# Causal keys zeroed after the exponential on GpSimd, size-8 heads rotated with a row shuffle, and a new stage plan, in a four-layer attention kernel

### Which function is being tuned?

```python
def _apply_rope(x, cos, sin):                  # HD = 8, d2 = 4
    x1, x2 = (x[..., :d2], x[..., d2:])
    return jnp.concatenate([x1 * c - x2 * s, x2 * c + x1 * s], axis=-1)

def _attn(q, k, v, causal):
    s = jnp.einsum('blhd,bmhd->bhlm', q, k)
    if causal:
        s = jnp.where(mask, s, -jnp.inf)       # mask: lower triangle
    p = jax.nn.softmax(s, axis=-1)
    return jnp.einsum('bhlm,bmhd->blhd', p, v)

h = _ln(x, ln1_g, ln1_b)
q, k, v = h @ sa_wq + sa_bq, h @ sa_wk + sa_bk, h @ sa_wv + sa_bv   # 16 heads of 8
a = _attn(_apply_rope(q * scale), _apply_rope(k), v, causal=True)
x = x + (a @ sa_wo + sa_bo)
h = _ln(x, ln2_g, ln2_b)                       # then the same with keys from the context, not causal
...
x + (jax.nn.gelu(h @ fc1_w + fc1_b) @ fc2_w + fc2_b)
```

### Which lines change?

1. In the causal attention's transposed scores the four matmuls that added the causal matrix are gone. ScalarE takes the exponential of unmasked scores, and GpSimd then writes 0 over the probabilities of later keys, with one `affine_select` over 128x1024 elements for each half of the heads. `PV` waits for GpSimd. The row maxima in stage `S` still add the matrix.
2. The keys and queries of attentions 1 and 2 are projected once, not also by weights with each head's halves exchanged (`R1s`, `R1c`). VectorE shuffles the rows of the product with the sines, which is one more instruction on 128x128 (or 128x77) elements in each of four places, and subtracts.
3. `START` and `TAKES` are new throughout: `PERIOD` is 70 in place of 73, and every stage is at another time. `var`, `rstd` and `square` get a second column for normalization 0.

```diff
-PERIOD = 73.0
+PERIOD = 70.0
...
-    ("ST", 0): dict(PE=42.65, ACT=45.62), ("PV", 0): dict(PE=48.62, DVE=52.44), ("out", 0): dict(PE=54.06, DVE=56.78),
...
-    ("up", 0): dict(PE=62.51, ACT=63.82), ("down", 0): dict(PE=65.47, DVE=66.83),
...
-    ("ST", 1): dict(PE=91.62, ACT=93.05), ("PV", 1): dict(PE=95.56, DVE=97.77), ("out", 1): dict(PE=99.29, DVE=99.87),
...
-    ("ST", 2): dict(PE=113.20, ACT=114.01), ("PV", 2): dict(PE=116.21, DVE=118.40),
...
-    ("up", 1): dict(PE=128.64, ACT=129.89), ("down", 1): dict(PE=134.90, DVE=137.36),
...
-    ("nm", 3): dict(DVE=156.96, PE=157.71, ACT=158.61), ("ST", 3): dict(PE=162.37, ACT=163.46),
...
-    ("apply", 7): dict(DVE=184.32, PE=187.19, ACT=188.57), ("up", 2): dict(PE=190.82, ACT=193.17, DVE=196.77),
...
-    ("ST", 4): dict(PE=216.54, ACT=218.48), ("PV", 4): dict(PE=220.68, DVE=224.74),
...
-    ("nm", 5): dict(DVE=269.64, PE=270.19, ACT=270.47), ("ST", 5): dict(PE=271.55, ACT=274.42),
...
-    ("up", 3): dict(PE=296.28, ACT=297.39), ("down", 3): dict(PE=301.64, DVE=302.86),
...
+    ("ST", 0): dict(PE=61.51, ACT=62.37), ("PV", 0): dict(PE=65.07, DVE=67.34), ("out", 0): dict(PE=68.84, DVE=69.48),
...
+    ("up", 0): dict(PE=75.15, ACT=76.68), ("down", 0): dict(PE=78.33, DVE=79.60),
...
+    ("ST", 1): dict(PE=99.36, ACT=101.18, POOL=103.79), ("PV", 1): dict(PE=111.39, DVE=113.92),
...
+    ("nm", 2): dict(DVE=131.91, PE=132.88, ACT=137.80), ("ST", 2): dict(PE=138.23, ACT=139.09),
...
+    ("apply", 5): dict(DVE=154.54, PE=154.89, ACT=155.97), ("up", 1): dict(PE=158.15, ACT=161.00),
...
+    ("ST", 3): dict(PE=191.76, ACT=193.21), ("PV", 3): dict(PE=197.80, DVE=201.98),
...
+    ("up", 2): dict(PE=220.26, ACT=223.41, DVE=228.17), ("down", 2): dict(PE=230.23, DVE=232.88),
...
+    ("nm", 4): dict(DVE=247.38, PE=249.03, ACT=249.91), ("ST", 4): dict(PE=251.35, ACT=253.40),
...
+    ("ST", 5): dict(PE=289.34, ACT=290.36), ("PV", 5): dict(PE=292.71, DVE=295.04),
...
+    ("apply", 9): dict(DVE=301.98, PE=302.62, ACT=302.98), ("up", 3): dict(PE=304.04, ACT=305.33),
...
-    ("ST", 1): dict(PE=0.66, ACT=2.05), ("PV", 1): dict(PE=2.03, DVE=1.35), ("out", 1): dict(PE=0.37, DVE=0.30),
...
+    ("ST", 1): dict(PE=0.71, ACT=2.05, POOL=4.40), ("PV", 1): dict(PE=2.08, DVE=1.35),
...
                 if a < 3:
-                    W, R = (W0, W1s, W1c)[a], (None, R1s, R1c)[a]
-                    mm = pe.matmul(at_bank(c, f"k{a}", nk), W[:, 1, :], src_k, start=True, stop=True)
-                    if a:
-                        mm = pe.matmul(at_bank(c, f"k{a}", nk, 128), R[:, 1, :], src_k, start=True, stop=True)
-                    mm.then_inc(filled(c, f"k{a}"), 1)
+                    W = (W0, W1s, W1c)[a]
+                    pe.matmul(at_bank(c, f"k{a}", nk), W[:, 1, :], src_k, start=True,
+                              stop=True).then_inc(filled(c, f"k{a}"), 1)
...
-                bs = biases(c, a) if ATT[a]["bias"] != "keys" else []
+                bs = biases(c, a) if ATT[a]["bias"] == "mask" else []
...
-                    pe.wait_ge(probs_ready[c], now.nth("probs_ready", (a, 1)))
+                    if ATT[a]["bias"] == "causal":
+                        pe.wait_ge(causal_ready[c], now.nth("causal_ready", 1))
+                    else:
+                        pe.wait_ge(probs_ready[c], now.nth("probs_ready", (a, 1)))
...
+                if st[0] == "ST":
+
+                    for u in range(2):
+                        pool.wait_ge(probs_ready[c], now.nth("probs_ready", (n, u)))
+                        pool.tensor_tensor(t.after_wait[:, u:u + 1], minus_half[:, :], minus_half[:, :], ALU.add)
+                        half = t.probs[:, 1024 * u:1024 * u + 1024].rearrange("k (h q) -> k h q", q=S)
+                        pool.affine_select(half, half, [[0, 8], [1, S]], ALU.is_ge, zero, base=0,
+                                           channel_multiplier=-1).then_inc(causal_ready[c], 1)
+                    return
...
-                    dve.scalar_tensor_tensor(t.qT[:, 0:128], bank(c, name)[:, 0:128], col(bias), turned("cos8"),
-                                             ALU.add, ALU.mult).then_inc(q_read[c], 1)
-                    dve.scalar_tensor_tensor(t.q_tmp[:, 0:128], bank(c, name)[:, 128:256], col(bias, True),
-                                             turned("sin8"), ALU.add, ALU.mult).then_inc(q_read[c], 1)
+                    dst, rot = t.qT[:, 0:128], t.q_tmp[:, 0:128]
+                    dve.scalar_tensor_tensor(rot, bank(c, name)[:, 0:128], col(bias), turned("sin8"), ALU.add,
+                                             ALU.mult).then_inc(q_read[c], 1)
+                    dve.wait_ge(q_read[c], now.nth("q_read", (a, 0)))
+                    dve.scalar_tensor_tensor(dst, bank(c, name)[:, 0:128], col(bias), turned("cos8"), ALU.add,
+                                             ALU.mult).then_inc(q_read[c], 1)
+                    link(dve.stream_shuffle(rot, rot, HALVES_OF_8))
                     dve.wait_ge(q_read[c], now.nth("q_read", (a, 1)))
-                    dve.tensor_tensor(t.qT[:, 0:128], t.qT[:, 0:128], t.q_tmp[:, 0:128],
-                                      ALU.add).then_inc(q_ready[c], 1)
+                    dve.tensor_tensor(dst, dst, rot, ALU.subtract).then_inc(q_ready[c], 1)
```

More of the change, by code:

```diff
@@ new lines @@
+    ("inputs",): dict(DVE=42.64, PE=33.45, ACT=34.56), ("kv", 0): dict(PE=39.92, DVE=43.58, ACT=41.09),
+    ("q", 0): dict(PE=50.69, ACT=52.43), ("S", 0): dict(PE=52.99, DVE=54.58),
+    ("stats", 0): dict(ACT=40.38, POOL=41.69), ("mask",): dict(DVE=61.57),
+    ("nm", 0): dict(DVE=56.48, PE=57.03, ACT=58.49), ("apply", 0): dict(DVE=54.16, PE=67.13, ACT=71.95),
+    ("ST", 0): dict(PE=61.51, ACT=62.37), ("PV", 0): dict(PE=65.07, DVE=67.34), ("out", 0): dict(PE=68.84, DVE=69.48),
+    ("stats", 1): dict(DVE=70.87, POOL=71.60), ("apply", 1): dict(DVE=72.69, PE=73.41, ACT=74.70),
@@ new lines @@
+    ("up", 0): dict(PE=75.15, ACT=76.68), ("down", 0): dict(PE=78.33, DVE=79.60),
+    ("stats", 2): dict(DVE=79.97, POOL=81.18), ("apply", 2): dict(DVE=82.23),
+    ("stats", 3): dict(DVE=82.73, POOL=83.43), ("apply", 3): dict(DVE=84.48, PE=86.83, ACT=87.16),
+    ("q", 1): dict(PE=87.95, DVE=88.54), ("kv", 1): dict(PE=87.93, DVE=88.95, ACT=89.63),
+    ("S", 1): dict(PE=91.15, DVE=93.67), ("nm", 1): dict(DVE=96.34, PE=97.18, ACT=98.06),
+    ("ST", 1): dict(PE=99.36, ACT=101.18, POOL=103.79), ("PV", 1): dict(PE=111.39, DVE=113.92),
@@ new lines @@
+    ("out", 1): dict(PE=116.51, DVE=117.15), ("kv", 2): dict(PE=114.58, DVE=121.17, ACT=115.85),
+    ("stats", 4): dict(DVE=117.69, POOL=119.04), ("apply", 4): dict(DVE=120.61, PE=121.65, ACT=122.00),
+    ("q", 2): dict(PE=122.63, DVE=123.22), ("S", 2): dict(PE=124.66, DVE=127.41),
+    ("nm", 2): dict(DVE=131.91, PE=132.88, ACT=137.80), ("ST", 2): dict(PE=138.23, ACT=139.09),
+    ("PV", 2): dict(PE=143.55, DVE=145.96), ("out", 2): dict(PE=147.75, DVE=148.33),
+    ("kv", 3): dict(PE=155.93, DVE=160.70, ACT=160.25), ("stats", 5): dict(DVE=151.55, POOL=152.90),
@@ new lines @@
+    ("apply", 5): dict(DVE=154.54, PE=154.89, ACT=155.97), ("up", 1): dict(PE=158.15, ACT=161.00),
+    ("down", 1): dict(PE=165.80, DVE=167.63), ("stats", 6): dict(ACT=168.11, POOL=168.76),
+    ("apply", 6): dict(DVE=170.82, PE=171.82, ACT=172.45), ("q", 3): dict(PE=174.09, DVE=177.93),
+    ("S", 3): dict(PE=182.03, DVE=186.39), ("nm", 3): dict(DVE=188.31, PE=189.23, ACT=189.68),
+    ("ST", 3): dict(PE=191.76, ACT=193.21), ("PV", 3): dict(PE=197.80, DVE=201.98),
+    ("oT", 3): dict(PE=204.44, ACT=206.28), ("out", 3): dict(PE=209.26, DVE=213.03),
@@ new lines @@
+    ("stats", 7): dict(ACT=213.48, POOL=214.13), ("apply", 7): dict(DVE=215.54, PE=217.36, ACT=217.69),
+    ("up", 2): dict(PE=220.26, ACT=223.41, DVE=228.17), ("down", 2): dict(PE=230.23, DVE=232.88),
+    ("copyT",): dict(PE=233.89, ACT=234.30), ("q", 4): dict(PE=235.03, DVE=236.57),
+    ("kv", 4): dict(PE=236.61, DVE=238.68, ACT=240.39), ("S", 4): dict(PE=242.36, DVE=244.40),
+    ("nm", 4): dict(DVE=247.38, PE=249.03, ACT=249.91), ("ST", 4): dict(PE=251.35, ACT=253.40),
+    ("PV", 4): dict(PE=256.09, DVE=258.65), ("out", 4): dict(PE=262.95, DVE=264.11),
@@ new lines @@
+    ("kv", 5): dict(PE=263.50, DVE=269.39, ACT=267.24), ("stats", 8): dict(DVE=264.41, POOL=265.11),
+    ("apply", 8): dict(DVE=266.16, PE=266.87, ACT=267.60), ("q", 5): dict(PE=272.19, DVE=275.35),
+    ("S", 5): dict(PE=280.29, DVE=283.12), ("nm", 5): dict(DVE=285.26, PE=285.89, ACT=288.27),
+    ("ST", 5): dict(PE=289.34, ACT=290.36), ("PV", 5): dict(PE=292.71, DVE=295.04),
+    ("out", 5): dict(PE=298.25, DVE=299.55), ("stats", 9): dict(DVE=299.85, POOL=300.69),
+    ("apply", 9): dict(DVE=301.98, PE=302.62, ACT=302.98), ("up", 3): dict(PE=304.04, ACT=305.33),
@@ L83 @@
+    ("down", 3): dict(PE=309.60, DVE=312.63), ("stats", 10): dict(DVE=313.46, POOL=320.83),
+    ("apply", 10): dict(DVE=321.88), ("QK", 0): dict(PE=58.04), ("QK", 1): dict(PE=98.59), ("QK", 2): dict(PE=135.18),
```

(85 more changed lines are left out.)

99 lines of the change are left out of this document (15 added, 84 removed).

### What did one profiled run look like?

The page is one execution under the profiler, slowest core; times in us unless marked ns, Lnnn a source line. Parts: engine busy times, 40 slices in busy tenths (PEclk is TensorE's granted clock), DMA queues, the critical chain, the costliest instruction groups (busy, mean ns, idle before and its releaser), DMA issues.

```text
span 5119.0 us, 174823 instructions
## 1 busy us (share of the span) xinstructions
PE 4412.9 (86%) x65933; PEld 3604.9 (70%) x65933; DVE 3483.0 (68%) x9980; ACT 2081.3 (41%) x3970; POOL 530.6 (10%) x1425
## 2 busy tenths in 40 slices
PE   1788888888888888898898888889888888889885
PEld 1677777777777777777777777777777777777774
DVE  1377667677677767777777766767767776777763
ACT  0234434444444444444444443443444444444441
POOL 0011011011011101101111101101101110110100
PEclk9799999999999999999999999999999999999996
DMA  2000000000000000000000000000000000000000
GB/s 65 3 5 3 9 4 4 8 3 9 3 8 5 3 9 3 9 3 8 5 3 9 3 9 3 3 9 3 9 3 8 5 3 9 3 9 3 3 3 2
DMA packets 65751, 34.98 MB, mean 7 GB/s; under 512 B 35640, under 2 KB 63761, under 8 KB 64913
## 3 DMA queue, kind: packets, MB, share of 16 engines
q1 hardware_dynamic: 64912, 23.29, 2.1%
HBM read 19.07 MB, written 4.19 MB: 5 GB/s over the span
## 4 chain that ended last, share of the span: by engine, by line
PE 61%; issue 15%; DVE 15%; ACT 6%; DVEq 1%; SPq 1%; ACTq 0%; POOL 0%; PEldq 0%; DMA 0%; POOLq 0%
PE pair L742 9%; PE pair L812 7%; PE pair L782 5%; PE pair L872 5%; PE pair L848 5%; PE pair L727 4%; PE pair L908 4%; ACT probs L985 3%; DVE nmax L1265 3%; PE pair L695 3%; PE pair L769 3%; PE pair L776 2%; PE pair L792 2%; PE pair L896 2%; PE pair L750 2%
## 5 line engine op out<-in xcount | busy, mean ns | idle before, releaser
L1265 DVE TENSOR_REDUCE nmax<-pair 128x8 f32<-128x616 f32 (+1 forms) x768 | 686.7, 936 | 301.3 <-PE pair L742 298.3
L985 ACT ACTIVATE probs<-pair 77x1024 f32<-77x1024 f32 (+1 forms) x640 | 617.5, 1016 | 89.6 <-PE pair L792 87.5
L742 PE MATMUL pair<-kT,qT 32*128 32x77 f32 (+1 forms) x9728 | 465.5, 323 | 139.6 <-DVE qT L1294 131.3
L969 ACT ACTIVATE nmT<-pair 128x128 fp32r<-128x128 f32 x384 | 99.2, 276 | 1009.8 <-PE pair L750 1009.6
L742 PEld LDWEIGHTS pair<-kT,qT 32*128 32x128 f32 x9728 | 315.7, 191 | 215.9 <-issue 200.8
L782 PE MATMUL pair<-qT,kT 32*77 32x128 f32 (+1 forms) x10240 | 371.3, 282 | 55.0 <-issue 45.5
L1073 POOL TENSOR_TENSOR rstd<-var,minus_half 128x1 f32<-128x1 f32 x704 | 393.6, 559 | 55.2
L782 PEld LDWEIGHTS pair<-qT,kT 32*77 32x77 f32 (+1 forms) x10240 | 302.8, 162 | 130.1 <-issue 124.1
L1071 POOL TENSOR_TENSOR var<-mv,eps_cols 128x1 f32<-128x1 f32 x512 | 100.4, 196 | 2817.5 <-DVE mv L1319 2817.4
L969 ACT ACTIVATE v<-pair 77x128 f32<-77x128 f32 (+4 forms) x384 | 150.9, 393 | 533.0 <-PE pair L674 533.0
L1302 DVE RECIPROCAL rsum<-pair 128x8 f32<-128x8 f32 x128 | 26.6, 208 | 471.5 <-PE pair L848 471.5
(11 more groups left out here) (198 smaller groups left out, 9282.5 us busy)
## 6 DMA issues: line engine op xcount, KB each, us to landing
x_in<-in_x SPq DMA_DIRECT2D x64, 64.0 KB
out<-y SPq DMA_DIRECT2D x64, 64.0 KB, 1.5
c_in<-in_ctx SPq DMA_DIRECT2D x64, 38.5 KB
mask_in<-in_mask_Bx1xSxS_ff SPq DMA_DIRECT2D x64, 38.5 KB
keys_in<-in_mask_Bx1x1xS_if SPq DMA_DIRECT2D x64, 38.5 KB
key_in<-in_mask_Bx1x1xS_if SPq DMA_DIRECT2D x64, 0.3 KB
W<-in_L_xattn_w_qkv SPq DMA_DIRECT2D x1, 768.0 KB
Wo<-in_L_xattn_Wo SPq DMA_DIRECT2D x1, 512.0 KB
```

The lines of the kernel that those rows point to most:

```text
L742: mm = pe.matmul(dst, qT, kT, start=not bs and s == 0, stop=s == halves - 1, skip_group_check=True)
L969: act.activation(dst, src, ACT.Identity, scale=scale, bias=bias).then_inc(event[c], 1)
L985: act.activation(t.probs[0:nk, 1024 * u:1024 * u + 1024], both_banks(c, name)[0:nk, :], ACT.Exp, bias=t.key_bias[0:nk, :] if a == 0 else 0 ...
L1265: dve.tensor_reduce(t.nmax[:, 8 * u:8 * u + 8].rearrange("p (j h) -> p j h", j=2), src, AX.X, ALU.max, negate=True).then_inc(score_read[c], 1)
```

### How fast was the old version?

| what | value |
|---|---|
| median of 3 runs | 5118.6 us (5108.72 to 5135.41) |
| profiled execution, its own time and its span | 5121.2 us, 5119.0 us |
| mean granted TensorE clock | 0.972 |
| PE busy | 4412.9 us (86%) |
| DVE busy | 3483.0 us (68%) |
| ACT busy | 2081.3 us (41%) |
| POOL busy | 530.6 us (10%) |
| chain that ended last, by engine | PE 61%, issue 15%, DVE 15%, ACT 6% |
| PE idle just before `PV` of attention 3 (L848), behind ACT probs L985 | 39.2 us |
| PE idle just before `PV` of attention 4 (L826), behind ACT probs L985 | 65.3 us |

### What did the forecast say?

TensorE, busy 66.75 of a 75.05 us beat at full granted clock, was taken to bound the kernel. 5119 - 134 (work taken off) - 67 (new order) = 4918, say 4920 us; range 4815 to 5035 in 8 cases of 10.

### What happened to the run time?

Change in run time: -2.4%.

| what | before | after |
|---|---|---|
| median | 5125.11 us (4 runs, 5108.72 to 5135.41) | 5001.53 us (4 runs, 4994.56 to 5006.91) |
| ratio after / before | | 0.9756, 95% interval 0.973 to 0.9783 |
| profiled execution, time and span | 5121.2, 5119.0 us | 5005.25, 5003.5 us |
| mean granted TensorE clock | 0.972 | 0.954 |
| PE, DVE, ACT, POOL busy | 4412.9, 3483.0, 2081.3, 530.6 us | 4366.4, 3556.1, 1865.3, 675.4 us |

The kernel is 2.4% faster. The forecast was 4920 us with a range of 4815 to 5035, so the time lies inside, 81 us above its centre.

What follows compares the result with a forecast made beforehand.

Steps and rivals of the forecast that it cites:

- The work taken off: On TensorE, four causal matmuls (1.19 us as a run) and four projections go: about 2.0 us a beat, 134 us in all.
- The new order: Three ScalarE table loads a beat in place of six, and fewer idle pieces: 1 us a beat, 67 us in all.
- An ordinary beat of 72.1 us: The predicted beat under the change, about 72.1 us in place of 75.05.
- The case of halved idle pieces: Should TensorE's idle pieces, 8.3 us a beat, halve, the time is near 4800 us.
- All beats alike: The span was taken as about 67 beats of 75.05 us, and the saving per beat multiplied by 67.
- The case against: GpSimd passes take 4 to 5 us each or hold VectorE up; beat 77 us, time about 5250 us.

### Why the prediction came near, and which of its steps missed

The main cause of the measured 2.4% is the shorter ordinary beat, 72.4 us in place of 75.5 (a beat is the time in which one sequence is finished; it is ordinary when the program doesn't jump back to the start of its loop in it, which is the turn), and 2.5 of these 3.1 us come from the new order of the stages, which takes idle time off TensorE. With the new plan (the stage table of after) and the old work (the operations of before) the ordinary beat took 73.0 us and the kernel 5075 us against 5119. The new work took off another 74 us under this plan (5001 us), about 27 us of it in ordinary beats and the rest in the beats in which the loop turns. The cost against both is the place at which the new plan lets the loop turn: with that point alone moved by 20 us in the order, the changed kernel took 4924 us.

The profiled runs, in us, with TensorE's idle time as the span less its busy time. The same matmuls are busy longer where the clock is lower, so a change in busy time at the same number of records is put down to the clock here.

| kernel | span | PE busy (records) | PE idle | clock |
|---|---|---|---|---|
| before | 5119.0 | 4412.9 (65933) | 706.1 | 0.972 |
| after | 5003.5 | 4366.4 (65164) | 637.1 | 0.954 |
| after, turn of the loop moved by 20 us | 4922.7 | 4293.5 (65164) | 629.2 | 0.977 |
| new plan, old work | 5076.4 | 4462.0 (65933) | 614.4 | 0.963 |
| old plan, new work | 5396.9 | 4563.7 (65164) | 833.2 | 0.920 |
| old plan, new work, causal matmuls put back | 5206.0 | 4438.4 (65420) | 767.6 | 0.957 |
| before, no table loads in the loop | 5062.8 | 4448.1 (65933) | 614.7 | 0.965 |

- **What bounds it.** The prediction said that TensorE, busy 66.75 us of a 75.05 us beat, bounds the kernel and that its idle pieces make up the rest. This held, with a term that the prediction left out: the granted clock, which it took as full. The plan alone took 92 us off the idle time, and 49 us of that came back as busy time at a lower clock.
- **The work taken off: mis-sized.** The step was "about 2.0 us a beat" for four causal matmuls and four projections. Between old and new work under the new plan, the ordinary beat went from 73.0 to 72.4 us, 0.6 us in place of 2.0. TensorE's busy time fell by 1.6 us (67.13 to 65.56 in one beat of each), but 1 us of it came back as idle time (5.4 to 6.3 us a beat). A new wait of TensorE is as large as that, for the keys of attention 1, which now go through a shuffle on VectorE:

```profile
PE pair L723 <- DVE kT L1194: 60.4, 63, 3.4
```

  This is 0.96 us a beat; with the new plan and the old work the same wait came to 4.1 us in the whole run. Most of what the new work brought is at the turn, whose beat took 83.1 us with the old work and 79.6 with the new, 3.5 us in each of 14 turns. With the old work TensorE's stops for nothing that the profile shows came to 66.7 us there, with the new work to 35.9 us and 12.4 us more of waiting for VectorE. Why the second stop is shorter with the new work is open.
- **The new order: mis-sized the other way.** The step was "1 us a beat" for fewer table loads and fewer idle pieces. The plan alone gave 2.5 us. The count of three loads in place of six was right (195 in 64 sequences against 382). With no table load at all, and the old order otherwise, the kernel took 5065 us, so the loads explain some of it: that run was idle on TensorE as little as the new plan with the old work (615 and 614 us). What else in the order counts, these runs don't separate.
- **An ordinary beat of 72.1 us.** It measured 72.4, but that is luck: 0.6 and 2.5 us stand in place of 2.0 and 1, and the two errors nearly cancel.
- **The case of halved idle pieces.** It was put "near 4800". By the prediction's own terms, with 8.3 us of idle time halved in each of 67 beats, it is 5119 - 134 - 278 = 4707 us. Nothing of the kind came: the idle time of the whole run fell by a tenth, from 706 to 637 us.
- **All beats alike: the step that failed.** The sum multiplied one beat by 67 and read the gain from a stretch without a turn. The trace of before already had the turn, as one beat in four of 77.8 us. In the new plan it took 79.6 where ordinary beats took 72.4: at the turn looked at closely TensorE stands still 2.55 us at the jump, has 1.1 us of work, waits again, and then runs about 10 us at 1.2 GHz, and a stretch of 7 to 10 us at this clock stands at each of the 14 turns. In the kernel before the stop was alike (2.10 us at one of them), but the clock stayed at 2.4 GHz at half of the turns and was down for a shorter time at the others. So a turn cost 7.2 us over an ordinary beat in place of 2.3, 69 us over 14 turns, and the first output came 14 us later; together 83 us, near the 81 us between the forecast of 4920 and the measured 5001. Moving the turn alone gave back 77 us, and 73 us less of TensorE's busy time with the same matmuls, as the mean clock rose from 0.954 to 0.977. The Trainium skill, in "TensorE: Matmul & The Clock Gate", Part 1, says that the engine's clock is gated between two levels by how busy it has been of late; the trace agrees in part, as the clock fell behind a stretch in which the engine was busy 2.17 of 5 us, and stayed up behind one with 2.70; but with the new work under the old plan it fell behind 2.94 of 5 us, so this share alone does not tell when.
- **GpSimd.** The prediction priced a pass at 1 to 2.5 us; it took 1.09 us, well inside the gap that the plan leaves, and no wait of TensorE on GpSimd shows. The case against (4 to 5 us a pass, or VectorE held up) didn't come. The pass didn't slow VectorE's reductions over the scores: below, the pair of reductions at 2515.43 us begins beside a pass, the pair at 2503.61 us has none beside it, and both take 2.36 us.

```profile
2503.61 2.36 DVE L1266 TENSOR_REDUCE nmax<-pair 128x8 f32<-128x1024 f32 x2 [0.23 <-DVE x L1311]
...
2515.02 1.09 POOL L1065 TENSOR_SCALAR_AFFINE_SELECT probs<-probs 128x1024 f32<-128x1024 f32 x1
2515.43 2.36 DVE L1266 TENSOR_REDUCE nmax<-pair 128x8 f32<-128x1024 f32 x2 [2.06 <-PE pair L738]
```

  A slowdown was near all the same, by a way that the prediction didn't name: under the old plan the same work took 5388 us, 5.1% above the kernel before. The causal matmuls had filled time in which TensorE waited for ScalarE; without them that wait grew from about 0.6 to 1.7 us, and behind it the clock fell in most beats. With those matmuls put back there, and GpSimd's pass kept, the kernel took 5204 us. The rest of that loss, 1.45% over the kernel before, is 62 us more of idle time and 26 us more of busy time at a lower clock; what brings the idle time is not settled.

### What carries over to other kernels?

Before you multiply a beat by its count, look for the beats that are longer and see what is in them; where a program loops, the jump has a price that depends on what work stands beside it, and here moving that point by 20 us cost nothing and gave 1.5%. Work that is taken off the busiest engine gives time only where that engine was not about to wait anyway: price it against the next wait in order, and look at the clock, since a hole of a microsecond more can cost several. When a change brings both new work and a new plan, run each alone; here the plan alone gave 1%, the work alone lost 5.1%, and together they gained 2.4%.

### What did the runs show of the hardware?

- Adding four matmuls (1.19 us as a run) to each beat made a kernel 184 us faster, with the mean granted clock going from 0.92 to 0.957.
- The granted clock of TensorE fell without a long standstill: the wait at one turn of the loop was 2.55 us (2.89 at the longest), and in the new work under the old plan the clock fell behind 1.71 us, with 2.94 of 5 us busy. Similar stretches (2.70 of 5 us) didn't bring it down, so a hole is a risk rather than a fixed price.
- With the same instructions and only the loop's jump at another point of the order, TensorE was busy 4293 us in place of 4366 and idle 629 us in place of 637: most of the price of the jump's place was the clock (0.954 against 0.977).
- With small input loads started beside the turn of the loop TensorE had a second stop of up to 1.2 us in 6 of 14 turns; with the loads started 10 us later that stop was gone, but its wait for VectorE grew by about as much (12.4 to 16.1 us), and the clock fell at every turn in both.
- GpSimd's `affine_select` over 128x1024 float32, in place, took 1.09 us, and VectorE's reductions over 128x1024 from PSUM were not slower beside it (2.36 us for two, with and without).
